# Contracting the small matmuls of a folded attention block over 64 partitions instead of 128 padded ones

### Which function is being tuned?

```python
# block 0 (64 inner channels), N = 1024
g, theta, phi = conv1x1(x, g_w, g_b).T, conv1x1(x, theta_w, theta_b).T, conv1x1(x, phi_w, phi_b)
y = matmul(matmul(theta, phi) / N, g)
x = x + conv1x1(y.T, out_w, out_b)
# block 1 (128 channels)
theta, phi = conv1x1(x, theta_w, theta_b), conv1x1(x, phi_w, phi_b)
attn = softmax(einsum('ncp,ncq->npq', theta, phi) / sqrt(128))
f = einsum('npq,ncq->ncp', attn, x)
out = x + conv1x1(f, conv1_w, conv1_b)
```

### Which lines change?

The tiles `wi`, `MT` and `R` get 64 partitions instead of 128. The three matmuls that read them contract over 64 partitions. The copy into R takes 64 rows of PSUM, still 128 columns. The memset of the padding of `wi` on VectorE goes with its semaphore; the memset of `MT` keeps only columns 64 to 127 of 64 partitions. ScalarE's first copy into MT no longer waits for that memset; TensorE still does. The loads are the same.

```diff
-        wi = sb("wi", [C, I_COLS])
+        wi = sb("wi", [CI, I_COLS])
-        MT = sb("MT", [C, C])
-        R = sb("R", [C, C])
+        MT = sb("MT", [CI, C])
+        R = sb("R", [CI, C])
...
-            sp.dma_start(wi[0:CI, :], inner).then_inc(wi_loaded, 16)
+            sp.dma_start(wi[:, :], inner).then_inc(wi_loaded, 16)
...
             pe.wait_ge(wi_loaded, 16)
-            pe.wait_ge(wi_padded, 1)
             out_times_inner(0)
...
-            def copy_m(b, first=False):
-                if first:
-                    act.wait_ge(pad_ready, 1)
+            def copy_m(b):
                 act.wait_ge(m_ready, b + 1)
-                nc.scalar.activation(MT[0:CI, 0:CI], ring[0:CI, M_SLOT, 0:CI], ACT.Copy,
+                nc.scalar.activation(MT[:, 0:CI], ring[0:CI, M_SLOT, 0:CI], ACT.Copy,
                                      scale=1.0 / PIX).then_inc(m_copied, 1)
 
             def copy_r(b):
                 act.wait_ge(r_ready, b + 1)
-                nc.scalar.activation(R[:, :], small[:, 0:C], ACT.Copy).then_inc(r_copied, 1)
+                nc.scalar.activation(R[:, :], small[0:CI, 0:C], ACT.Copy).then_inc(r_copied, 1)
...
-            nc.vector.memset(wi[CI:C, :], 0.0).then_inc(wi_padded, 1)
...
-            nc.gpsimd.memset(MT[:, :], 0.0).then_inc(pad_ready, 1)
+            nc.gpsimd.memset(MT[:, CI:C], 0.0).then_inc(pad_ready, 1)
```

More of the change, by code:

```diff
@@ L128, in build @@
         x_loaded = sem("x_loaded")
-        idle_ready, wi_padded = sem("idle_ready"), sem("wi_padded")
+        idle_ready = sem("idle_ready")
         identity_ready, pad_ready, table_ready = sem("identity_ready"), sem("pad_ready"), sem("table_ready")
@@ L597, in _ @@
             nc.scalar.activation(T_w_hi[:, :], w[:, W_T:W_T + C], ACT.Copy).then_inc(w_hi, 1)
-            copy_m(0, True)
+            copy_m(0)
             copy_r(0)
```

### Where does the old version spend its time?

One profiled execution on the slowest core, in us unless ns is written; L12 is line 12 of the kernel. 1 busy time (PEld: TensorE's weight loads), 2 busy tenths in 40 slices (PEclk: granted clock), 3 DMA queues, 4 the chain that ended last, 5 costly groups with the idle time before them and its releaser, 6 DMA issues.

```text
span 175.0 us, 2722 instructions
## 1 busy us (share of the span) xinstructions
PE 167.1 (96%) x974; PEld 137.0 (78%) x974; DVE 132.6 (76%) x190; ACT 102.5 (59%) x176; POOL 35.9 (21%) x32
## 2 busy tenths in 40 slices
PE   7799997999999999999999999999999999998994
PEld 7683685878888888968889888968888788876694
DVE  0316889897997776996987777897989689899811
ACT  3034477858673465958673374958675557656410
POOL 1106500005003100644102200544202202330000
PEclk9999999999999999999999999999999999999999
DMA  4600000003001000013001000010001000100011
GB/s 138 192 0 0 4 0 0 0 4 120 0 2 62 0 4 0 0 60 124 0 0 60 0 0 0 0 60 0 0 0 51 9 4 0 60 2 0 0 64 60
DMA packets 2537, 4.71 MB, mean 27 GB/s; under 512 B 288, under 2 KB 992, under 8 KB 2528
## 3 DMA queue, kind: packets, MB, share of 16 engines
q1 hardware_dynamic: 2096, 4.26, 7.0%
q10 hardware_dynamic: 432, 0.33, 0.7%
HBM read 2.49 MB, written 2.10 MB: 26 GB/s over the span
## 4 chain that ended last, share of the span: by engine, by line
PE 69%; DVE 13%; ACT 7%; issue 5%; DMA 4%; SPq 1%; ACTq 0%; DVEq 0%
PE ring L254 24%; PE ring L334 19%; PE turned L304 10%; DVE negmax L699 5%; DVE PT_lo L714 4%; DMA X<-x_dram 4%; ACT P L570 3%; PE ring L244 3%; PE ring L317 3%; ACT PT_hi L579 2%; PE ring L262 2%; PE ring L208 2%; PE ring L219 2%; DVE V_lo L693 1%; PE turned L208 1%
## 5 line engine op out<-in xcount | busy, mean ns | idle before, releaser
L579 ACT ACTIVATE PT_hi<-turned 128x512 fp32r<-128x512 f32 x62 | 35.9, 596 | 24.3 <-PE turned L304 24.3
L699 DVE TENSOR_REDUCE negmax<-ring 128x1 f32<-128x1024 f32 x32 | 39.1, 1220 | 13.6 <-PE ring L254 13.4
L570 ACT ACTIVATE P<-ring,negmax 128x1024 f32<-128x1024 f32 x32 | 35.8, 1119 | 21.5 <-DVE negmax L699 21.5
L714 DVE TENSOR_TENSOR PT_lo<-turned,PT_hi 128x512 fp32r<-128x512 f32 x62 | 42.1, 683 | 4.9 <-ACT PT_hi L579 4.9
L304 PE MATMUL turned<-identity,P 128*128 128x128 f32 x256 | 36.1, 274 | 2.4 <-DVE P L707 1.7
L304 PEld LDWEIGHTS turned<-identity,P 128*128 128x128 f32 x256 | 30.3, 141 | 9.4 <-DVE P L707 1.9
L707 DVE TENSOR_SCALAR P<-P,rden 128x1024 f32<-128x1024 f32 x32 | 28.5, 890 | 1.1
L334 PE MATMUL ring<-PT_hi,V_hi 128*128 128x512 f32 x56 | 23.8, 425 | 0.3
L334 PE MATMUL ring<-PT_hi,V_lo 128*128 128x512 f32 x56 | 22.1, 395 | 0.0
L334 PE MATMUL ring<-PT_lo,V_hi 128*128 128x512 f32 x56 | 22.1, 395 | 0.0
L254 PE MATMUL ring<-Phi_hi,T_hi 128*128 128x512 f32 x62 | 21.2, 423 | 0.0
(11 more groups left out here) (102 smaller groups left out, 198.3 us busy)
## 6 DMA issues: line engine op xcount, KB each, us to landing
out_dram<-result SPq DMA_DIRECT2D x7, 256.0 KB, 2.0
X<-x_dram SPq DMA_DIRECT2D x3, 512.0 KB, 3.3
X_first<-x_dram SPq DMA_DIRECT2D x2, 256.0 KB, 4.2
w<-weights_dram ACTq DMA_DIRECT2D x1, 194.0 KB, 5.6
out_dram<-result SPq DMA_DIRECT2D x1, 192.0 KB, 1.9
wi<-inner_dram SPq DMA_DIRECT2D x1, 64.2 KB, 5.9
pg_w<-pg_weights_dram ACTq DMA_DIRECT2D x1, 64.0 KB, 3.3
pg_b<-pg_bias_dram ACTq DMA_DIRECT2D x1, 64.0 KB, 5.5
```

The source lines that it names most:

```text
L570: nc.scalar.activation(P[:, t % P_BUFFERS, :], ring[:, slots[t], :], ACT.Exp, bias=negmax[:, t:t + 1], accum_out=den[:, t:t + 1]).then_inc ...
L579: nc.scalar.activation(PT_hi[:, g, half_chunks(h), k * TILE:(k + 1) * TILE], turned[:, columns(h)].rearrange("p (j r) -> p j r", j=CHUNKS_ ...
L699: nc.vector.tensor_reduce(negmax[:, t:t + 1], ring[:, slots[t], :], AX.X, ALU.max, negate=True).then_inc(max_ready, 1)
L714: nc.vector.tensor_tensor(PT_lo[:, g, half_chunks(h), rows], turned[:, columns(h)].rearrange("p (j r) -> p j r", j=CHUNKS_PER_HALF), PT_hi ...
```

### How long did it take before?

| | |
|---|---|
| Median of 3 runs | 176.96 us |
| Profiled execution, its own time | 177.18 us |
| Its span in the profile | 175.0 us |
| TensorE matmul, busy | 167.1 us (96%), 974 instructions |
| TensorE weight load, busy | 137.0 us (78%), 974 |
| VectorE, busy | 132.6 us (76%), 190 |
| ScalarE, busy | 102.5 us (59%), 176 |
| GpSimd, busy | 35.9 us (21%), 32 |
| TensorE share of the chain that ended last | 69% |

### Did it help?

The kernel now needs 0.97% more time.

The changed kernel takes 178.76 us (median of 4 runs, 178.70 to 178.81) against 177.07 us for the kernel before in the same comparison (4 runs, 176.89 to 177.39): a ratio of 1.0097 with a 95% interval of 1.0083 to 1.0111, so 1.7 us slower. The span of the profiled execution grew from 175.0 to 176.7 us at the same granted clock of 1.00.

The account below looks back on a forecast made before the run. The prediction took TensorE to bound the kernel where the change acts. Three visits to 64 rows an image, 12 in all at 0.13 us, add 1.6 us with nothing gained elsewhere: 178.5 us, range 176.8 to 180.2.

Parts of the forecast that it names:

- slower as likeliest: Whole kernel: chance 0.61 slower, against 0.32 within 0.2% and 0.07 faster.
- the mechanism: TensorE's three small matmuls (L230, L237, L239): using 64 rows among 128-row neighbours costs time at each change of shape.
- the gaps around L219: TensorE queue gaps of 0.17 us into L219 and 0.06 out; against usual overlaps, 0.20 us in and 0.14 out.
- nothing gained elsewhere: VectorE and GpSimd: nothing waits for the removed memset work, and time taken off engines other than TensorE is worth nothing.
- The way to a faster kernel: Start-up: 64-row matmuls cost no switch and image 0 begins about 0.2 us earlier, giving 176.7 us; chance of faster 0.07.
- the size of a visit: TensorE into 64 rows and back: 0.13 us estimated for each of 12 visits, three an image.
- 12 x 0.34 = 4.1 us: Upper bound on TensorE's added time: 12 visits, each at L219's full 0.20 us in and 0.14 us out.
- all of TensorE's added time moves the end: Stretches with an image's small matmuls: TensorE bounds the kernel, so time added to its queue moves everything behind it.
- 11.00 us busy of 11.00: TensorE's busy time in the stretches holding an image's small matmuls, read as showing that it bounds the kernel there.
- 1.6 us: Predicted slowdown of the whole kernel: 12 visits to 64 rows at 0.13 us each.

### Why was the prediction right, and which of its steps failed?

The main cause of the 1.7 us is the change of active rows on TensorE. With the three small matmuls alone (L230, L237 and L239) put on 64 of the 128 partitions, and every memset, wait, tile and copy left as before, the kernel took 178.74 us against 177.01; the full change took 178.76. Each time the array goes from a matmul over 128 rows to one over 64 rows or back, the next weight load starts later by about 0.20 us (0.09 us out of the one-column product L239). It is the change that costs and not the 64-row matmul: with the identity's product moved out from between the two 64-row products, so that they are neighbours, the kernel took 177.43 us, and they followed each other at 0.22 us, as 128-row neighbours do. The same reordering with all matmuls at 128 rows took 176.99 us, no change.

The prediction gave 178.5 us, range 176.8 to 180.2, and slower as likeliest. Point by point:

- **Held: the mechanism.** It took the gaps around L219, the 64-column product, as the sign that a change of shape costs, and carried them over to 64 rows. L230 got just that gap, 0.17 us, and three visits to 64 rows and back for each image are what the trace shows. The Trainium skill, page "TensorEngine Tiling (Array Packing)", Key Properties, says that changing the tiling mode drains TensorE. By that rule the time is lost at each change and not in the matmuls, and the trace agrees: weight loads of 64-row neighbours start 0.22 us apart, those across a change 0.41 to 0.43 us behind a 128-column product. Whether the array really drains, no run shows.
- **Held: nothing gained elsewhere.** The memset of `wi` and most of that of `MT` are gone, and the copy into R went from about 282 to 266 ns, with no effect on the end: the kernel that keeps all of them and has only the three matmuls over 64 rows took the same time. The way to a faster kernel, a start-up shorter by 0.2 us, did not come about: the second half of L219 began 0.05 us earlier than before, and 0.17 to 0.19 us earlier in three kernels that keep every memset, so the difference is not the change's.
- **Failed: the size of a visit.** The sum took 0.13 us for a visit (into 64 rows and back), on the ground that part of L219's gap might be semaphore handling, and called 12 x 0.34 = 4.1 us the most there could be. A visit adds 0.40 us at L230, 0.39 us at L237 and 0.29 us at L239, 1.08 us an image and 4.3 us for four: nearly three times what was taken and a little over that bound.
- **Failed: that all of TensorE's added time moves the end.** The prediction read 11.00 us busy of 11.00 in a stretch that ended at 75.00 us. Right behind it, at 76 and 78 us, TensorE's weight loads waited 0.35 and 0.56 us for VectorE's low parts; after the change, 0 and 0.16 us. These waits took up most of the added time. L230 alone over 64 rows added 0.39 us to the queue in image 1, all of it given back by L334, and the kernel took 177.18 us, no measurable change from 177.01. The fold alone (L237 and L239) added 0.68 us an image and took 177.79 us.
- **The two misses offset each other.** In the full change the start costs 0.72 us (from -0.05 to +0.67 us behind the kernel before), since A of image 0 has to be ready before the scores can start; image 0's own stretch 0.44 us; and images 1 and 2 cost 0.26 and 0.34 us, what is left of 1.08 us each when 0.7 to 0.8 us of waiting is used up. (Four folds: A of image 0 at the start, and those of images 1, 2 and 3 during images 0, 1 and 2.) 0.72 + 0.44 + 0.26 + 0.34 = 1.76 us, against 1.7 measured. So 1.6 us came out near the truth by luck, from a visit taken at a third of its price and a hiding place overlooked.
- **Not additive.** L230 alone cost 0.17 us and the fold's two products alone 0.78 us, together 1.73 us: both are paid out of the same slack, the time that TensorE waits anyway, and what the one has used the other does not find. At the start it is the same: 0.14 and 0.40 us alone, 0.72 us together.

### What carries over to other kernels?

A small matmul among full-size ones was better left at the neighbours' number of rows, with zeros in the unused partitions, than cut to its true size: in this kernel (fp32, 64 rows among 128) it streams the same columns either way, and most changes of rows cost about 0.2 us of TensorE's queue. Where some must run at fewer rows, put them next to each other; that alone brought 1.3 of 1.7 us back. To price time added to a busy engine, look for its next wait behind the place, in the gaps between weight loads and not in busy shares, and remember that two additions ahead of one wait share its slack.

### What did the runs show of the hardware that was not expected?

Leaving 64 rows behind a one-column matmul cost 0.09 us where behind 128-column ones it cost 0.18 to 0.20, and entering cost 0.20 wherever no wait hid it. That suits a change that lets the matmul in flight end before the next weight load begins; no run varied the columns of one product, so this is argued only.

VectorE's scaling of P takes 0.75 us in most places and much longer beside GpSimd's low part of X. Timeline of both engines in the kernel before, then in the kernel after:

```profile
71.40 2.36 POOL L810 TENSOR_TENSOR X_lo<-X,X_hi 128x1024 fp32r<-128x1024 f32 x1 [13.94 <-ACT X_hi L530]
72.63 1.68 DVE L707 TENSOR_SCALAR P<-P,rden 128x1024 f32<-128x1024 f32 x1
```

```profile
72.47 2.36 POOL L806 TENSOR_TENSOR X_lo<-X,X_hi 128x1024 fp32r<-128x1024 f32 x1 [12.99 <-ACT X_hi L527]
74.06 1.32 DVE L703 TENSOR_SCALAR P<-P,rden 128x1024 f32<-128x1024 f32 x1
```

Before, the two run together for 1.13 us (71.40 + 2.36 - 72.63) and the scaling takes 1.68; after, for 0.77 us (72.47 + 2.36 - 74.06), and it takes 1.32: 0.36 us less of both. (GpSimd's next instruction runs beside the last 0.6 us of the scaling in both kernels, so it does not make the difference.) In both the scaling ends 0.55 us after this GpSimd instruction. With L230 alone over 64 rows it ended 0.56 us after it as well: it began 0.31 us later than before (72.94 us), took 1.34 us and ended 0.03 us earlier (74.28 against 74.31). So here VectorE's pace follows the end of GpSimd's instruction, and a later start of the scaling cost nothing: as far as these durations tell, one of the reasons why the chain through VectorE no longer sets TensorE's pace after the change. The Trainium skill, page "Advanced Engine Details and Errata", VectorE Performance Modes, says that VectorE's second SBUF port is shared with GpSimd, so that GpSimd's instructions and those VectorE instructions that use two ports can block each other. The durations here agree, though no run changed GpSimd's work alone, so that the port is the cause is not shown.
